# Attention probabilities transposed in 64-row halves, each half into a PSUM bank of its own

## What was changed

Each 128x128 tile is transposed as two halves of 64 rows. The half `r` goes to bank `PT + r`, whichever head it belongs to, in pieces of 64 columns laid one behind the other by head, column tile and row tile. In the whole there are 16 transposes in a pair slot and 8 in a mix slot. ScalarE's copy reads both banks and puts the pieces at their places in `pt`, whose layout stays as it was. In a mix slot it now reads 256 columns of each bank, before 512 of one.

```diff
--- before.py
+++ after.py
@@ -502,8 +502,9 @@
                 if before is not None:
                     act.wait_ge(a_av, before.n)
                 m = 1 if s.is_mix else 2
-                act.activation(pt[:, s.two, 0:m, :, :].rearrange("p h t n -> p (h t n)"),
-                               psum[:, PT:PT + m, :].rearrange("p h n -> p (h n)"), ACT.Copy).then_inc(a_pt, 1)
+                act.activation(pt[:, s.two, 0:m, :, :].rearrange("p h c (t r n) -> p r (h c t) n", t=T, r=2),
+                               psum[:, PT:PT + 2, 0:m * N].rearrange("p r (q n) -> p r q n", n=K), ACT.Copy)\
+                   .then_inc(a_pt, 1)
 
             def relu(i, par, p):
                 s = pair_at(i, par, p, "relu")
@@ -902,8 +903,11 @@
                 for h in range(1 if s.is_mix else 2):
                     for col in range(T):
                         for t in range(T):
-                            last = pe.transpose(bank[PT + h][:, col * N + t * P:col * N + (t + 1) * P],
-                                                u[:, s.buf, h, t, col * P:(col + 1) * P], ident[:, :])
+                            for r in range(2):
+                                rows = slice(r * K, (r + 1) * K)
+                                to = ((h * T + col) * T + t) * K
+                                last = pe.transpose(bank[PT + r][:, to:to + K],
+                                                    u[rows, s.buf, h, t, col * P:(col + 1) * P], ident[rows, rows])
                 last.then_inc(a_tr, 1)
 
             def apply(i, par, p):
```

## The computation

```python
def gat_layer(x, graph, W, b):
    h = x @ W
    s = jnp.einsum('bnd,bmd->bnm', h, h) * graph
    s = jnp.where(s == 0.0, NEG_INF, s)
    a = jax.nn.softmax(s, axis=2)
    return jnp.einsum('bnm,bmd->bnd', a, h) + b
heads = jax.vmap(lambda W, b: gat_layer(flow_x, graph, W, b))(Wh, bh)   # 8 heads
cat = jnp.moveaxis(heads, 0, 2).reshape(B, N, H * D)
x = jax.nn.leaky_relu(cat, negative_slope=0.01)
out = gat_layer(x, graph, W_out, b_out)
return jax.nn.leaky_relu(out, negative_slope=0.01)
```

## Baseline

| what | value |
|---|---|
| median of 3 runs | 795.28 us (791.9 to 795.68) |
| profiled execution | 795.17 us, span 793.4 us |
| TensorE matmuls busy | 727.8 us (92%), 6365 instructions |
| TensorE weight loads busy | 511.0 us (64%) |
| VectorE busy | 660.7 us (83%) |
| ScalarE busy | 612.2 us (77%) |
| GpSimd busy | 438.1 us (55%) |

### One profiled run, no edit

The page is one execution under the profiler, slowest core; times in us unless marked ns, Lnnn a source line. Parts: engine busy times, 40 slices in busy tenths (PEclk is TensorE's granted clock), DMA queues, the critical chain, the costliest instruction groups (busy, mean ns, idle before and its releaser), DMA issues.

```text
span 793.4 us, 19878 instructions
## 1 busy us (share of the span) xinstructions
PE 727.8 (92%) x6365; PEld 511.0 (64%) x6365; DVE 660.7 (83%) x933; ACT 612.2 (77%) x1800; POOL 438.1 (55%) x796
## 2 busy tenths in 40 slices
PE   1898568999999999999999999999999999999994
PEld 1665445666666667666676666666666666666663
DVE  5475457989999999999999999898999999999972
ACT  1222237888889988898888888988888888889882
POOL 5655315565656555555565656565555655565641
PEclk9999759999999999999999999999999999999997
DMA  7000000000000000000000000000000000000000
GB/s 170 1 0 1 1 20 8 12 11 15 15 13 13 13 13 13 13 13 13 13 13 13 13 13 13 13 13 10 10 13 7 13 13 13 13 13 13 7 8 7
DMA packets 25829, 12.05 MB, mean 15 GB/s; under 512 B 12360, under 2 KB 25680, under 8 KB 25808
## 3 DMA queue, kind: packets, MB, share of 16 engines
q1 hardware_dynamic: 22736, 10.76, 5.5%
q10 hardware_dynamic: 3072, 1.02, 0.6%
HBM read 3.38 MB, written 2.10 MB: 7 GB/s over the span
## 4 chain that ended last, share of the span: by engine, by line
PE 64%; ACT 20%; DVE 6%; issue 6%; POOL 2%; DMA 1%; ACTq 0%; POOLq 0%; SPq 0%; DVEq 0%
PE psum L930 15%; PE psum L905 15%; PE psum L890 11%; ACT pt L505 8%; ACT u L492 7%; PE psum L945 5%; PE psum L852 5%; PE psum L961 4%; PE psum L956 3%; ACT cat L517 2%; PE psum L741 2%; PE psum L734 2%; ACT y L466 2%; POOL sq L321 1%; DVE hn L564 1%
## 5 line engine op out<-in xcount | busy, mean ns | idle before, releaser
L374 POOL TENSOR_SCALAR u<-u,rs 128x256 f32<-128x256 f32 x576 | 344.3, 617 | 8.6 <-DVE rs L667 7.8
L492 ACT ACTIVATE u<-u,shift 128x256 f32<-128x256 f32 x576 | 285.0, 500 | 9.6 <-POOL shift L362 9.6
L633 DVE TENSOR_TENSOR u<-psum,neg_adj 128x1024 f32<-128x1024 f32 (+1 forms) x160 | 175.9, 1099 | 55.1 <-PE psum L890 54.0
L362 POOL TENSOR_SCALAR shift<-least_u 128x4 f32<-128x4 f32 (+1 forms) x160 | 31.7, 198 | 298.6 <-DVE rs L667 191.0
L643 DVE SCALAR_TENSOR_TENSOR u<-u 128x1024 f32<-128x1024 f32 (+1 forms) x160 | 187.0, 1169 | 3.4
L654 DVE TENSOR_REDUCE least_u<-u 128x4 f32<-128x1024 f32 (+1 forms) x160 | 175.8, 1099 | 0.2
L905 PE MATMUL psum<-ident,u 128*128 128x128 f32 x1152 | 162.8, 283 | 5.2 <-POOL u L374 5.2
L905 PEld LDWEIGHTS psum<-ident,u 128*128 128x128 f32 x1152 | 124.6, 142 | 57.1 <-issue 55.1
L505 ACT ACTIVATE pt<-psum 128x1024 f32<-128x1024 f32 (+1 forms) x160 | 148.9, 931 | 5.7 <-PE psum L905 5.7
L930 PE MATMUL psum<-pt,z_now 128*64 128x256 f32 x1024 | 135.6, 385 | 15.9 <-ACT pt L505 12.9
L890 PE MATMUL psum<-zt_now,y 64*128 64x256 f32 x1024 | 139.2, 391 | 1.0 <-DVE u L633 0.5
(11 more groups left out here) (74 smaller groups left out, 573.3 us busy)
## 6 DMA issues: line engine op xcount, KB each, us to landing
zt_now<-zt SPq DMA_DIRECT2D x64, 64.0 KB, 2.0
xs<-in_x_dram SPq DMA_DIRECT2D x4, 512.0 KB, 11.2
z_now<-z SPq DMA_DIRECT2D x32, 64.0 KB, 2.0
out_dram<-xs SPq DMA_DIRECT2D x32, 64.0 KB, 1.6
head_w<-in_L_gnn_Wh_dram ACTq DMA_DIRECT2D x2, 256.0 KB
adj_raw<-in_adj_dram SPq DMA_DIRECT2D x1, 256.0 KB, 4.7
out_w<-in_L_gnn_W_out_dram ACTq DMA_DIRECT2D x1, 256.0 KB
l_raw<-in_L_gnn_weight_dram ACTq DMA_DIRECT2D x2, 80.0 KB, 4.7
```

The lines of the kernel that those rows point to most:

```text
L374: last = pool.tensor_scalar(here, here, rs[:, s.buf, h * T + t:h * T + t + 1], 1.0, ALU.mult, ALU.mult)
L492: last = act.activation(here, here, ACT.Exp, bias=shift[:, s.buf, row], scale=-MASKED, accum_out=total[:, s.buf, row])
L633: dve.tensor_tensor(u[:, s.buf, 0:m, :, :].rearrange("p h t n -> p h (t n)"), psum[:, SC:SC + m, :], adj2, ALU.mult).then_inc(a_u, 1)
```

## Expected

TensorE was taken to bound the kernel: 128 pair slots x 0.15 plus 32 mix slots x 0.075 give 22 us, 60% or 13 us reaching the end, so 782 us, between 765 and 808.

## On the chip

| | before | after |
|---|---|---|
| median | 795.0 us (791.9 to 795.68) | 751.94 us (748.23 to 753.05) |
| profiled execution's span | 793.4 us | 751.3 us |
| TensorE matmuls busy | 727.8 us (92%) | 667.6 us (89%) |
| TensorE weight loads busy | 511.0 us (64%) | 460.9 us (61%) |
| VectorE busy | 660.7 us (83%) | 651.3 us (87%) |

A forecast was written before the change was run, and what follows sets the result against it.

The forecast's parts named there:

- the saving of a slot: Transposes of a pair slot: 0.80 to 0.92 us against 1.02, saving 0.10 to 0.22 us, estimated at 0.15.
- That TensorE sets the pace: Steady part: TensorE busy 97.99 of 100 us, so what it wins or loses in the transposes mostly reaches the end.
- That the two row halves run side by side: Transposes: both row halves load and stream together, streaming falls by half, and weight loads become the limit.
- The price of a pair of pieces: Transposes: a pair of 64-row loads about every 0.11 us, eight pairs in 0.80 to 0.92 us.
- That about 60% of it reaches the end: Whole kernel: of 22 us of TensorE time saved, 60% reaches the end, 13 us.
- The prediction's reason: Mix slots: ScalarE's work is waited for there, so they hand part of a gain back; no separate size given.
- That ScalarE's gathering copy costs nothing extra: ScalarE's copy of the transposes: as many elements as before, 931 ns; its 64-element runs cost nothing.
- The strongest way to the other side: Transposes: loads don't overlap, a pair costs 0.165 us, a slot's transposes 1.32, kernel 838 us; slower overall had chance 0.23.

The follow-up runs named there:

- the halves in turn: Changed kernel with the upper 64-row pieces of all tiles transposed first, then all the lower ones: 764.67 us, ratio to before 0.9641.
- more halves: Changed kernel with the first head's eight half transposes made twice in each pair slot: 761.34 us, ratio to before 0.9587.

## Afterwards

### Why the prediction was wrong in size

Predicted were 782 us, 13 us off; the change took 43.1 us off, with 751.94 us. The main cause of the gain is that TensorE works on the two 64-row halves of a tile side by side: a pair of pieces takes 0.062 us, where a whole tile takes 0.11. The prediction had the direction and this mechanism. It went wrong in the saving of a slot, 0.15 us against a measured 0.52, because it mis-sized the price of a pair and left out a second, smaller cause.

- **That TensorE sets the pace** before the change: right. It was busy 98 of 100 us, and 56 us of added whole transposes on the kernel before made it 40.6 us longer, so already then not every us of it counted.
- **That the two row halves run side by side**: right, and this is the main cause of the gain. With alternating halves sixteen pieces start 0.029 us apart; with all pieces taken from the same 64 rows, and nothing else changed, they start 0.063 us apart and the kernel takes 792.85 us, 0.9975 of before. The Trainium skill says it in "TensorEngine Tiling (Array Packing)", Key Properties: different tiles can execute weight load and matmul in parallel. The factor of two here agrees.
- **The price of a pair of pieces**: this step failed. The prediction took 0.10 to 0.115 us, bound by weight loads, and so a saving of 0.15 us in a pair slot. A pair costs 0.062 us, and the slot saved 0.52. All three rows behind the price were misread. The 0.103 us between the loads of whole tiles was taken for the cost of a load. Loads of the same 128 columns in 64-row pieces, each with 64 columns streamed behind it instead of 128, start 0.063 us apart on one row half and 0.029 us apart on two. That fits a pace set by the streamed columns, but for loads of 128 rows it is argued and not shown. The 0.11 us of a pair of y weights came from plain float32 matmuls, which run in two passes with loads of 184 to 191 ns; a transpose runs in one, with loads of 138 to 141 ns. And the 0.20 us from two transposes with 64-row weights to the next line, 0.10 each, held a change of weights: in the trace the second starts 0.056 us behind the first, and the next line's 128-row weights 0.15 us behind the second. The price of a piece on one row half stood in the trace of the kernel before: eight such transposes in its set-up start 0.061 us apart. In "TensorE: Matmul & The Clock Gate", LDWEIGHTS (loading the stationary operand), the Trainium skill prices a load in ns as its columns over 1.2, an estimate of 107 ns for 128 columns; the measured 63 ns between the loads of transposes on one row half lies below it, and the measurement decides, while loads of plain float32 matmuls, with 64 columns streamed behind each, started 0.11 us apart, near it. The same section says that the time goes by columns and not by rows; the mean durations agree, 142 ns for the transposes' loads of 128 rows and 140 ns for 64.
- **The change of row tiling was left out of the sum.** Before, the load path stood still for 0.17 us behind the whole tiles, ahead of 64-row weights; the 1.02 us of eight tiles, from which the prediction subtracted, held this gap. After, the transposes have 64 rows themselves, and the gap is gone. One whole tile put ahead of the pieces brought it back: 0.26 us to the first piece, of which 0.11 are the tile and 0.15 the switch. What stands ahead of the transposes, 0.38 us of standstill of the load path behind 128-row weights, stayed. The Trainium skill, "TensorEngine Tiling (Array Packing)", Key Properties, says that changing the tiling mode drains TensorE; the trace agrees, and puts 0.15 us on it here.
- **The sum of a slot** then closes. From its first transpose to the scores a pair slot took 1.35 us. Without the switch it would be 1.20 (worked out); cut into pieces on one row half it is 1.26 (measured); with the halves side by side it is 0.83 (measured). So -0.15, +0.06, -0.43: together -0.52 us. Over 128 pair slots and 32 mix slots of -0.28 us that is 75.5 us, where the prediction had 22.
- **That about 60% of it reaches the end**: 43.1 of 75.5 us are 57%, but the match is in part luck. The share isn't fixed: work added to the kernel before arrived at 72%, work added to the changed kernel at 29% (32 us of it made the kernel 9.4 us longer), so of a saving as small as the 22 us that was predicted a larger share would likely have arrived (argued, not run). The prediction's reason, that about once a graph TensorE waits for ScalarE, holds for a part: in 400 us of the steady stretch it waited 6.1 us for ScalarE's copy before, in 19 waits, and 15.1 us after, in 21. Over 32 graphs that is some 13 of the 32 us lost (an estimate: 32/21 x 15.1 - 32/19 x 6.1). Beyond it VectorE and ScalarE are as tight as TensorE now: they are busy 96 and 95 of 100 us, and VectorE's share of the chain of work that ended last went from 6% to 20%.
- **That ScalarE's gathering copy costs nothing extra**: right, 929 ns against 931.
- **The strongest way to the other side**, pairs of 0.165 us because loads don't overlap, and 838 us in all, didn't come. Even with no overlap at all a pair takes 0.126 us and the kernel 792.85 us.

What stays open: whether the second bank is needed. Both halves in one bank wasn't tried, as it would have two row halves write into one bank at once. The Trainium skill, "TensorEngine Tiling (Array Packing)", Gotcha 1, says that different row tiles cannot access the same PSUM bank at the same time; no run here shows it.

### What to carry to other kernels

A transpose of a 128-row tile by TensorE can be cut into two 64-row pieces, each with its own PSUM bank; alternated, a pair cost 0.062 us here where the whole tile cost 0.11, and where the matmuls behind them use 64-row weights the change of tiling between the two goes too. The distance between two loads in a trace need not be the price of a load, and the distance to the next line can hold a change of weights; look for a long row of the same instructions. And a float32 matmul's rows don't price a float32 transpose, as it has twice the instructions. Before multiplying a saving by the number of slots, look at how close the second and third engine are: here they were at 91 and 89 of 100 us, and little more than half of the saving arrived.

### What the runs showed of the hardware

- A plain float32 matmul is two loads and two matmuls in the trace (16 for the 8 issued), 0.11 us apart with 64 streamed columns and 128-row weights; a float32 transpose is one of each.
- TensorE can start work ahead of earlier instructions, matmuls too: with the upper halves transposed first and then the lower, a later line's matmul started 0.06 us before the last three transposes; with all pieces on the upper rows one started 0.06 us before the last (605.94 against 606.00 us). The rows don't name its row half; that it is the idle one fits both kernels.
- Going from 128-row to 64-row weights cost 0.15 us a time. From the second of two transposes with 64-row weights to the next line's 128-row weights it was 0.15 us too.
- In the window from 300 to 700 us GpSimd's residual add (L384) takes 1423 ns in the mean after the change and took 463 before, with the same operands. Its share of busy time rose from 58 to 70 of 100 us. Single adds in the attention part take either 0.46 or 1.42 us. In the changed kernel, and in the kernels with the halves in turn, with a whole tile ahead and with more halves, each long one overlapped VectorE's copy of the attended values (L677), and no short one did. No run here was made to show why, nor whether it costs time at the end.
